# Causal attention: the mask moved from matmuls on TensorE to a select on GpSimd over a copy of the scores

### What is the reference?

```
y = einsum('bnd,hde->bhne', x, Wkqv) + bkqv     # 16 heads, x: 8 x 256 x 128 after a layer norm
k, q, v = y[..., :128], y[..., 128:256], y[..., 256:]
A = einsum('bhnd,bhmd->bhnm', q, k) / sqrt(128)
A = where(tril, A, -inf)
A = softmax(A)
sa = einsum('bhnm,bhmd->bnhd', A, v)
x = x + sa @ Wp + bp
```

### Which lines change?

The mask matmuls and their tables are gone. ScalarE copies the 384 columns of scores from PSUM to one of two SBUF buffers, GpSimd sets the part beyond the diagonal of both 128 x 128 diagonal blocks to -1e30 there, and VectorE takes the same two maxima from the buffer. TensorE may write a scores bank again when the copy is done (before: when the maxima were taken); ScalarE may write a buffer again when the maxima of two heads before are taken. The table of slots stays as it is. One buffer is new, the other is the memory of two weight tables that are no longer needed by then.

```diff
+            masked = [sb("masked0", [P, P + SEQ], F32), ready.v_parts]
...
# GpSimd
+                def scores(b, p, h):
+                    if causal:
+                        pool.wait_ge(s_kept, HEADS * b + h + 1)
+                        pool.sem_inc(cut_begun, 1)
+
+                        for c in range(CH):
+                            diag = masked[h % 2][:, c * SEQ:c * SEQ + P]
+                            last = pool.affine_select(out=diag, in_=diag, compare_op=ALU.is_ge, fill=MASKED, base=0,
+                                                      pattern=[[-1, P]], channel_multiplier=1)
+                        last.then_inc(s_cut, 1)
...
# ScalarE
+                def scores(b, p, h):
+                    if causal:
+                        n = HEADS * b + h
+                        act.wait_ge(s_done, n + 1)
+                        behind(act, max_done, n - 1)
+                        act.copy(masked[h % 2][:, :], ps_s[h % 2][:, 0:P + SEQ]).then_inc(s_kept, 1)
...
# VectorE
                 def scores(b, p, h):
-                    dve.wait_ge(s_done, HEADS * b + h + 1)
+                    dve.wait_ge(s_cut if causal else s_done, HEADS * b + h + 1)
                     if causal:
-
-                        dve.tensor_reduce(row_max[p][:, h, 0:1], ps_s[h % 2][:, 0:P], AX_X, ALU.max)
-                        dve.tensor_reduce(row_max[p][:, h, 1:2], ps_s[h % 2][:, P:P + SEQ], AX_X,
+                        dve.tensor_reduce(row_max[p][:, h, 0:1], masked[h % 2][:, 0:P], AX_X, ALU.max)
+                        dve.tensor_reduce(row_max[p][:, h, 1:2], masked[h % 2][:, P:P + SEQ], AX_X,
                                           ALU.max).then_inc(max_done, 1)
...
# TensorE
                 def scores(b, p, h):
-                    behind(pe, max_done, HEADS * b + h - 1)
                     out = ps_s[h % 2]
                     if causal:
+                        behind(pe, s_kept, HEADS * b + h - 1)
                         pe.wait_ge(proj_lo, b * UNITS + h // 2 + 1)
-                        pe.matmul(out[:, 0:P], t_hi[p][:, h, 0:P], x_hi[p][:, 0:P], start=True, stop=False)
-                        pe.matmul(out[:, 0:P], ident_bf, causal_bf, start=False, stop=True)
-                        pe.matmul(out[:, P:P + SEQ], t_hi[p][:, h, P:SEQ], x_hi[p][:, :], start=True, stop=False)
-                        last = pe.matmul(out[:, SEQ:SEQ + P], ident_bf, causal_bf, start=False, stop=True)
+                        pe.matmul(out[:, 0:P], t_hi[p][:, h, 0:P], x_hi[p][:, 0:P], start=True, stop=True)
+                        last = pe.matmul(out[:, P:P + SEQ], t_hi[p][:, h, P:SEQ], x_hi[p][:, :], start=True, stop=True)
                     else:
+                        behind(pe, max_done, HEADS * b + h - 1)
```

More of the change, by code:

```diff
@@ L100, in layer_norm_stats @@
 def layer_norm_stats(nc, sem, x_res, mean_var, stats, rstd, work, sums_ready=True):
-    moments, std_in, std_out = sem("moments"), sem("std_in"), sem("std_out")
+    moments, std_out = sem("moments"), sem("std_out")
+    all_moments = TILES if sums_ready else 2 * TILES
     with nc.Block() as block:
@@ L115, in _ @@
                 dve.bn_aggr(mean_var[:, t, :], stats[:, t, :]).then_inc(moments, 1)
-            dve.wait_ge(moments, TILES if sums_ready else 2 * TILES)
-            dve.tensor_scalar(rstd, mean_var[:, :, 1], LN_EPS, None, ALU.add).then_inc(std_in, 1)
+            dve.wait_ge(moments, all_moments)
+            dve.tensor_scalar(rstd, mean_var[:, :, 1], LN_EPS, None, ALU.add).then_inc(moments, 1)
             dve.wait_ge(std_out, 1)
@@ L127, in _ @@
                 work["scalar_first"](act)
-            act.wait_ge(std_in, 1)
+            act.wait_ge(moments, all_moments + 1)
             act.activation(rstd, rstd, ACT.Sqrt).then_inc(std_out, 1)
@@ L135, in layer_norm_stats, with attention @@
                 {"sync": block.sync, "gpsimd": block.gpsimd, "tensor": block.tensor}[name](work[name])
-def attention(nc, kept, causal, x_res, mean_var, rstd, stats, cst, ident, ident_bf, causal_bf, weights, split_w=None,
+def attention(nc, kept, causal, x_res, mean_var, rstd, stats, cst, ident, weights, split_w=None,
               later=None, ready=None, first=None):
@@ L176, in attention @@
             loaded, hi_made = sem("loaded"), sem("hi_made")
-            with nc.sbuf_tensor("a_wqk", [P, WCOLS], F32) as wqk, nc.sbuf_tensor("to_cast", [P, 2, P], F32) as to_cast:
+            with nc.sbuf_tensor("a_wqk", [P, WCOLS], F32) as wqk, nc.sbuf_tensor("to_cast", [P, P], F32) as to_cast:
                 first_loads, casts, consts_in = first
@@ L261, in attention @@
             m_done, cut_begun, cut_done, shift_in = sem("m_done"), sem("cut_begun"), sem("cut_done"), sem("shift_in")
+            s_kept, s_cut = sem("s_kept"), sem("s_cut")
         else:
@@ L378, in _ @@
                 pipeline(dict(center=center, norm=nothing, low=nothing, v=nothing, project=nothing, spread_k=spread_k,
-                              scores=nothing, split=split, shifted=shifted, values=nothing, end=nothing,
+                              scores=scores, split=split, shifted=shifted, values=nothing, end=nothing,
                               shift=nothing, keep_shift=nothing), pool.Fori)
@@ L450, in _ @@
                 pipeline(dict(center=nothing, norm=norm, low=nothing, v=nothing, project=project, spread_k=nothing,
-                              scores=nothing, split=split, shifted=shifted, values=values, end=end,
+                              scores=scores, split=split, shifted=shifted, values=values, end=end,
                               shift=nothing, keep_shift=keep_shift), act.Fori)
@@ L725, in __init__ @@
                     self.o_all0[:, :, :].rearrange("p g (h k) -> p (g h) k", k=P)]
-        self.wv, self.wo, self.wv_row0, self.bo = (self.sb(n, [P, P], F32) for n in ("wv", "wo", "wv_row0", "bo"))
+        self.wo, self.bo = (self.sb(n, [P, P], F32) for n in ("wo", "bo"))
+        self.v_parts = self.sb("v_parts", [P, P + SEQ], F32)
+        self.wv, self.wv_row0 = self.v_parts[:, 0:P], self.v_parts[:, P:2 * P]
         self.bq, self.bk = (self.sb(n, [P, HEADS], F32) for n in ("bq", "bk"))
@@ L1339, in hybrid_kernel @@
         rstd = sb("rstd", [P, TILES], F32)
-        ones_bf, below_bf, ident_bf, causal_bf = (sb(n, [P, P], BF16) for n in ("ones_bf", "below_bf", "ident_bf", "causal_bf"))
+        ones_bf, below_bf = (sb(n, [P, P], BF16) for n in ("ones_bf", "below_bf"))
         gate_w = [sb(f"gate_{n}", [P, EXPERTS, FF], F32R) for n in ("hi", "lo")]
@@ L1359, in first_loads @@
             for dst, src in ((x_res[:, :, :], ins["x"].rearrange("(t p) d -> p t d", p=P)),
-                             (to_cast[:, :, :], ins["cast"]), (router_w[:, :], ins["router_w"]),
+                             (to_cast[:, :], ins["cast"]), (router_w[:, :], ins["router_w"]),
                              (router_b[:, :], ins["router_b"])):
@@ L1366, in casts @@
             dve.wait_ge(small, SMALL_LOADS * 16)
-            for dst, src in ((ones_bf, cst("ones")), (ident_bf, ident), (below_bf, to_cast[:, 0, :]), (causal_bf, to_cast[:, 1, :])):
+            for dst, src in ((ones_bf, cst("ones")), (below_bf, to_cast[:, :])):
                 dve.tensor_copy(dst[:, :], src)
@@ L1373, in hybrid_kernel @@
                router_b, ins["moe_consts"], xn_dram, y_dram, rings)
-        attn = (x_res, mean_var, rstd, stats, cst, ident, ident_bf[:, :], causal_bf[:, :])
+        attn = (x_res, mean_var, rstd, stats, cst, ident)
         with ExitStack() as causal_ctx:
@@ L1410, in constants @@
     below = i[:, None] < i[None, :]
-    causal = np.where(i[None, :] <= i[:, None], 0.0, MASKED)
-    return c, m, np.stack([below, causal], 1).astype(np.float32)
+    return c, m, below.astype(np.float32)
 def kernel(**inputs):
```

### What does the profiler show before the change?

How to read it: one execution, slowest core, us unless ns; L and a number is a source line. 1 busy time by engine, 2 the same in 40 slices (tenths; PEclk the granted TensorE clock), 3 DMA queues, 4 the chain that set the end, 5 groups by cost and what they waited for, 6 DMA issues and landing times. The chain is left out here.

```text
span 867.5 us, 17105 instructions
## 1 busy us (share of the span) xinstructions
PE 707.3 (82%) x5200; PEld 569.5 (66%) x5201; DVE 508.4 (59%) x1383; ACT 369.8 (43%) x841; POOL 340.9 (39%) x492
## 2 busy tenths in 40 slices
PE   1888888888695999992689999999998545999991
PEld 1656666665484888881576876877786344888881
DVE  3767777776374555555655665665653354555554
ACT  5266666665441333332333543544453312333332
POOL 1645555555034666641012222222222114666641
PEclk9679999998855999996669999999999756999996
DMA  8400000000010111113000000000000011111115
GB/s 313 180 1 1 2 0 0 0 0 0 23 36 22 43 47 45 42 38 106 1 2 3 2 2 2 0 1 1 0 1 2 26 32 25 43 47 45 42 35 155
DMA packets 24192, 29.59 MB, mean 34 GB/s; under 512 B 4177, under 2 KB 20178, under 8 KB 23634
## 3 DMA queue, kind: packets, MB, share of 16 engines
q1 hardware_dynamic: 19026, 18.51, 6.6%
q0 software_dynamic: 5120, 10.50, 4.6%
HBM read 20.47 MB, written 8.39 MB: 33 GB/s over the span
## 5 line engine op out<-in xcount | busy, mean ns | idle before, releaser
L375 POOL TENSOR_SCALAR_AFFINE_SELECT cw_probs<-cw_probs 128x256 f32<-128x256 f32 x128 | 52.1, 408 | 179.4 <-ACT cw_probs L417 179.3
L1304 POOL DMA_INDIRECT y_dram<-m_ys,m_dst_row x80 | 78.7, 984 | 69.3 <-DVE m_ys L1254 69.3
L1215 ACT COPY m_hid_t<-m_ps 128x256 f32<-128x256 f32 x80 | 29.8, 372 | 156.0 <-PE m_ps L1174 156.0
L852 POOL DMA_INDIRECT m_xs<-xn_dram,m_src_row x80 | 77.4, 968 | 45.6 <-issue 20.7
L520 DVE TENSOR_REDUCE a_row_max<-a_ps_s 128x2 f32<-128x512 f32 x128 | 85.1, 684 | 16.6 <-PE a_ps_s L626 14.2
L417 ACT ACTIVATE cw_probs<-c_ps_st 128x512 f32<-128x512 f32 (+1 forms) x128 | 62.4, 491 | 70.4 <-PE c_ps_st L578 68.3
L1182 PEld LDWEIGHTS m_ps<-down_w,m_hid_t 128*128 128x128 f32 x640 | 82.8, 191 | 10.8 <-issue 4.6
L1182 PE MATMUL m_ps<-down_w,m_hid_t 128*128 x640 | 85.1, 276 | 1.3 <-DVE m_hid_t L1246 1.3
L357 POOL TENSOR_TENSOR a_k_st<-a_k_all,consts 96x256 fp32r<-96x256 f32 x128 | 73.7, 610 | 29.2 <-DVE a_k_all L508 29.2
L421 ACT ACTIVATE a_probs<-a_ps_st 128x512 f32<-128x512 f32 x128 | 73.2, 597 | 19.3 <-PE a_ps_st L660 17.7
L1246 DVE COPY m_hid_t<-m_ps 128x256 f32<-128x256 f32 x80 | 34.0, 425 | 57.1 <-PE m_ps L1174 57.1
(11 more groups left out here) (237 smaller groups left out, 1880.8 us busy)
## 6 DMA issues: line engine op xcount, KB each, us to landing
m_y<-y_dram SPq DMA_DIRECT2D x16, 256.0 KB, 4.7
gate_lo<-in_gate_w SPq DMA_DIRECT2D x1, 2048.0 KB, 9.8
up_lo<-in_up_w SPq DMA_DIRECT2D x1, 2048.0 KB, 14.2
down_w<-in_down_w SPq DMA_DIRECT2D x1, 2048.0 KB, 18.6
xn_dram<-m_xn SPq DMA_DIRECT2D x8, 256.0 KB, 2.4
m_xs<-xn_dram,m_src_row POOLq DMA_INDIRECT x80, 2.6
y_dram<-m_ys,m_dst_row POOLq DMA_INDIRECT x80, 2.3
cw_probs<-in_c_wqT SPq DMA_DIRECT2D x1, 1024.0 KB
```

The source lines that it names most:

```text
L375: pool.affine_select(out=diag, in_=diag, compare_op=ALU.is_ge, fill=0.0, base=0, pattern=[[0, 2], [1, P]], channel_multiplier=-1).then_inc ...
L852: pool.indirect_dma_start(out=xs[t % RING][:, :], out_offset=None, in_=xn_dram[:, :], in_offset=bass.IndirectOffsetOnAxis(ap=src_row[:, t: ...
L1304: pool.indirect_dma_start(out=y_dram[:, :], out_offset=bass.IndirectOffsetOnAxis(ap=dst_row[:, t - 2:t - 1], axis=0), in_=ys[(t - 2) % RIN ...
```

### How long did it take before?

| what | value |
|---|---|
| median of 3 runs | 870.08 us (868.85 to 870.74) |
| profiled execution, its span | 869.21 us, 867.5 us |
| busy over the span: TensorE / VectorE / ScalarE / GpSimd | 707.3 / 508.4 / 369.8 / 340.9 us |
| granted TensorE clock, mean of the span | 0.893 of full |
| masking matmuls L619 and L621, starts | 424 to 656 us, 128 each, 230 ns as recorded |
| maxima out of PSUM, L516 and L517 | 128 each, 285 and 414 ns |
| PSUM copy with cast on ScalarE, 128 x 512, L397 | 64, 586 ns |
| select on GpSimd, 128 x 256, L375 | 128, 408 ns |

### What happened to the run time?

Slower: a run takes 2.7% more time than it did.

The changed kernel takes 893.43 us (median of 5 runs, 892.02 to 897.77) against 870.08 us before; the ratio is 1.0268, with a 95% interval of 1.0248 to 1.0288. The profiled execution has a span of 896.0 us (before: 867.5); at 897.77 us it is the slowest of the five, 4.3 us above their median, so that what its trace says of a step or of the clock is a little more than the median holds.

A forecast was written before the change was run, and what follows sets the result against it. The prediction took TensorE to set the pace in the causal stage, at the full clock. From 870 us it took 25 off for the matmuls and added 9 for the batch-end wait and 8 for VectorE: 862 us, range 844 to 880.

The forecast's parts named there:

- Taking out the mask matmuls saves 0.2 us a head, 25 us: TensorE, causal stage: two identity matmuls and weight loads leave each head's path, 128 times, about 0.2 us each, 25 us saved.
- Each maximum comes 1.1 us later, so the wait at the end of a batch costs 9 us: End of each batch: copy and two selects delay the last maximum and TensorE's shift by 1.1 us, 9 us over 8.
- A fall of the clock: Strongest way to a slower kernel: TensorE held up 4 us a batch instead of 2, lowering the clock; slower had 0.31.
- the 878 us named with it: Kernel time forecast if ScalarE and VectorE hold TensorE up by 4 us a batch and the granted clock falls.
- VectorE, held up by the selects, costs 1 us a batch where projections and scores alternate, through the low part of a projection: Projection stretch: VectorE waits for a select before the low part that frees a projection bank, 1 us a batch, 8 us.
- ScalarE, with nearly twice the work in the projection stretch: Projection stretch: ScalarE, with in-order VectorE, holds TensorE up 4 us a batch instead of 2, about 878 us; slower had 0.31.

### Why was the prediction wrong?

862 us was forecast, with 880 us as the upper end; 893.43 us was measured. The main cause: the masking selects on GpSimd stand between the last scores of a batch and the shift that TensorE waits for. That wait grew from 1.32 to 4.40 us a batch, 24.6 us in 8 batches, and behind it the granted clock fell to half, which cost 11.3 us more, as a run with the wait filled by matmuls shows. With the selects alone left out, and ScalarE's copy kept, the kernel took 865.66 us.

- **Taking out the mask matmuls saves 0.2 us a head, 25 us: right as a size at the full clock, not as a gain of the kernel.** In the trace a head and the matmuls behind it went from 0.67 to 0.46 us. With the two matmuls alone taken out of the kernel before, the undisturbed step from one batch's shift to the next was 2.64 us shorter, 21 us for 8 batches, but the whole only 11.6 us: in four of the steps the clock now fell to 0.89 to 0.94 on average.
- **Each maximum comes 1.1 us later, so the wait at the end of a batch costs 9 us: wrong, and the step that failed.** The wait grew by 3.08 us, which is 24.6 us in 8 batches. The sum took the operations of the chain (a copy of 0.48 us, as measured; two selects of 0.5 us, measured 0.54) and left out what stands ahead of them in their queues. GpSimd's queue holds the next batch's bias addition ahead of the selects of the last two heads, and that addition waits for VectorE: 1.31 us idle and 0.86 us of work. Moving the addition behind those selects took 1.18 us off the wait and 11.7 us off the kernel. A part of what was left stood on ScalarE, which began the copy of the last head 0.78 us after that head's scores. Of the 3.08 us, leaving the selects out takes away 2.34 (4.40 to 2.06); with neither copy nor selects, and no mask matmuls, the wait is 1.60 us, so that the copy adds about 0.46 and the earlier end of TensorE's scores 0.28.
- **A fall of the clock was named only as a way to a slower kernel, with TensorE held up by 4 us a batch, and the sum gave it nothing: wrong.** The hold-up did come to 4 us a batch (3.08 us at the shift and about 0.9 us elsewhere), by GpSimd's queue in the main, but the 878 us named with it left hardly anything for the clock. Behind every one of these waits, from the second batch on, the trace shows 0.50 of the full clock for several microseconds. With the wait filled by matmuls that nothing reads the clock stayed at 1.00, the step fell from 33.86 to 31.81 us and the kernel to 882.13 us. A delay of the shift alone, put into the kernel before with all its matmuls, gave 903.62 us, 32.5 us more, of which 24 us is the wait. The Trainium skill, page "TensorE: Matmul & The Clock Gate", section "What's actually happening", calls the slow clock the default, which activity releases; the trace agrees, with 0.50 behind the idle wait and 1.00 where it was filled.
- **VectorE, held up by the selects, costs 1 us a batch where projections and scores alternate, through the low part of a projection: about right in size, in place by half, and read from the traces only.** New in a batch are waits of TensorE's weight loads of 0.5 us for the low part of a projection and 0.5 us for the normalised output, both on VectorE; in the loop of the kernel before there were none of these, nor were there with the selects left out. The matmuls themselves stood idle for less of it, 0.3 us at the normalised output. The steps at the full clock fit the size: with the addition moved and the wait filled, a step of 30.83 us had a wait longer by 2.0 us and, without the mask matmuls, 2.85 us less of other work (2.64 and 0.21, as in the account below) than one of 30.80 us before, which leaves 0.9 us. No run took these waits out alone.
- **ScalarE, with nearly twice the work in the projection stretch, was named as what could hold TensorE up: it was not what made the kernel slower.** Its copy adds about 0.46 us to the wait, but the run that keeps its copies and drops the selects was 0.5% faster than the kernel before.

The account of one step: +3.08 us of wait, +2.05 us of clock, about +1.0 us of small waits, and for the matmuls -2.64 us (the undisturbed step without them) and another -0.21 us, since the wait in that step was longer by this (1.55 against 1.34 us). The sum is +3.3 us, and +3.00 us was measured. The parts are from different runs, and the steps of the changed kernel from its slowest execution, so a few tenths stay open: by the medians the clock is 11.3 us, 1.4 us a batch. Whether the clock falls behind a given wait can't be told from the length of the wait, and what else decides stays open.

### What carries over to other kernels?

When work moves from a busy engine to idle ones, look for the place where the busy engine waits for the last result of a batch, and add up the whole chain to it, with what already stands in the queues of the engines that the chain now passes; an engine that is idle on average can still be 2 us late there. Slack on the receiving engine is no price list: GpSimd was busy for 13.99 of 60 us before, and the path through it cost 27.8 us. And a wait on TensorE is priced with the clock behind it: a stretch at 1.00 that has less work, or a longer gap, may not stay at 1.00.

### What did the runs show of the hardware?

- The clock may fall behind short waits too, and the length of the wait alone does not decide. Without the selects, six of the seven later waits of 1.96 to 2.26 us were followed by about 0.5 of the full clock, and one of 2.04 us (ending at 623.49) was not. With only the mask matmuls taken out, the clock fell behind all three waits of 1.55 us and one of 1.97 us (0.63 in the 5 us from 500 on, around the one ending at 500.96), and it stayed at 1.00 behind longer ones of 1.72 and 1.78 us (ending at 471.67 and 590.83). In the kernel before it stayed at 1.00 behind six waits of 1.34 to 1.42 us; behind the last, of 1.26 us, where a wait of 1.80 us for a DMA follows, it fell. Where the waits were filled, it stayed at 1.00, from the second batch on, behind what was left of them, up to 1.66 us. What else decides was not tried.
- So useless matmuls can pay: 14 of them in each wait, 3.2 us at the full clock, made the changed kernel 11.3 us faster, and the two mask matmuls of a head gave back 11.6 of the 21 us that they took at the full clock when they were dropped.
- A queue of GpSimd is taken in order even where the second entry is ready and the first is not: the copied scores lay ready at 546.54, and the selects began at 548.63 behind the addition. The Trainium skill says so in "TensorE: Matmul & The Clock Gate", section "Architectural detail: the array is 16× 32×32, not 1× 128×128", where it calls ScalarE's and VectorE's queues strictly first in, first out, and GpSimd's so for each of its cores; these rows agree.
- In the changed kernel's trace the select on GpSimd of 128 x 128 takes 292 ns and that of 128 x 256 406 ns, so two halves cost more than one of double width; a pair occupies 0.54 us, since the second starts before the first has ended.
